# Tokens of four images as one row in tiles of 512, in place of tiles of 448 inside each image

## The diff under test

All 4 images of a core are one row of 12544 tokens, cut into tiles of 512 with 4 chunks of 128. That is 24 whole tiles and a last one of 256 tokens, so `NT` becomes 25. The images end inside tiles 6, 12 and 18 (at token 64, 128 and 192 of the tile). In such a tile `attend` sums the rows of one image, waits for VectorE to take that sum out of `p_a`, and then sums the rows of the next; `query` uses the weights of either image for its rows; `second_norm` is done in two pieces. `PIXELS` keeps the group norm's pieces at 448 pixels, and `PARTS` is set to the new slots. The tail begins at tile 18, in which the third image ends and the fourth begins.

```diff
-TOK = PAIR * S
-CH = 4
-TILE = CH * TOK
-TPI = L // TILE
-NT = B * TPI
+CH = 4
+TOK = 128
+TILE = CH * TOK
+TOKENS = B * L
+NT = -(-TOKENS // TILE)
...
+def images_of(n):
+
+    low, high = TILE * n, TILE * n + width(n)
+    return [(i, max(low, L * i) - low, min(high, L * (i + 1)) - low)
+            for i in range(image_of(low), image_of(high - 1) + 1)]
+
+
+def first_tile(i):
+    return L * i // TILE
+
+
+def last_tile(i):
+    return (L * (i + 1) - 1) // TILE
...
+def sums_before(n):
+
+    return sum(len(images_of(t)) for t in range(min(n, NT)))
...
-TAIL = NT - TPI
+TAIL = first_tile(B - 1)
...
-    (gn_steps("mid", 1), 18, 1),
+    (gn_steps("mid", 1), 15, 1),
     (quads(["back"], 2), 22, 2),
     (stats("mid", 2), 23, 2),
-    (gn_steps("mid", 2), 44, 1),
-    (quads(["back"], 3), 50, 4),
-    (stats("mid", 3), 51, 4),
-    (gn_steps("mid", 3), 76, 1),
+    (gn_steps("mid", 2), 40, 1),
+    (quads(["back"], 3), 44, 3),
+    (stats("mid", 3), 45, 3),
+    (gn_steps("mid", 3), 64, 1),
...
                     pe.wait_ge(s_khat, n + 1)
                     wait(pe, s_norm, done(n + 1 + LAG_A))
-                    wait(pe, s_acc, n)
-                    for k in range(CH):
-                        mm = pe.matmul(p_a, k_hat[:, C * k:C * k + C], kv[:, n % 2, k, C:2 * C],
-                                       start=(k == 0), stop=(k == CH - 1))
-                    mm.then_inc(s_a, 1)
+                    for number, (i, _, _) in enumerate(images_of(n)):
+                        wait(pe, s_acc, sums_before(n) + number)
+                        parts = rows_of(n, i)
+                        for k, low, high in parts:
+                            mm = pe.matmul(p_a, k_hat[low:high, C * k:C * k + C], kv[low:high, n % 2, k, C:2 * C],
+                                           start=(k == parts[0][0]), stop=(k == parts[-1][0]))
+                        mm.then_inc(s_a, 1)
...
-                    wait(pe, s_acc, done(n - LAG_A))
-                    if due(n - LAG_FOLD - 1) and (n - LAG_FOLD - 1) % TPI == TPI - 1:
-                        pe.wait_ge(s_wqa, image(n - LAG_FOLD - 1) + 1)
-                    for k in range(CH):
+                    wait(pe, s_acc, sums_before(n - LAG_A))
+                    for i in ends(n - LAG_FOLD - 1):
+                        pe.wait_ge(s_wqa, i + 1)
+                    for k in range(chunk_count(n)):
...
+                    for number, (i, _, _) in enumerate(images_of(n), start=sums_before(n)):
+                        dve.wait_ge(s_a, number + 1)
+                        wait(dve, s_acc, number)
+                        if n == first_tile(i):
+                            wait(dve, s_abd, i)
+                            dve.tensor_copy(a_acc[:], p_a).then_inc(s_acc, 1)
+                        else:
+                            dve.tensor_tensor(a_acc[:], p_a, a_acc[:], ALU.add).then_inc(s_acc, 1)
+                        if n == last_tile(i):
+                            dve.wait_ge(s_acc, number + 1)
+                            wait(dve, s_wqa_mm, i)
+                            dve.tensor_tensor(a_bd[:], a_acc[:], head_mask, ALU.mult).then_inc(s_abd, 1)
```

More of the change, by code:

```diff
@@ L48, with image_of, width, chunk_count @@
 LN_EPS = 1e-5
-PAIR = 2
-TOK = PAIR * S
-CH = 4
-TILE = CH * TOK
-TPI = L // TILE
-NT = B * TPI
+CH = 4
[3 more added lines that the diff above has]
+NT = -(-TOKENS // TILE)
+TPI = L // TILE
+PAIR = 2
 WP = S // PAIR
 QUADS = WP // CH
+PIXELS = L // QUADS
+def image_of(token):
+    return token // L
+def width(n):
+    return min(TILE, TOKENS - TILE * n)
+def chunk_count(n):
+    return width(n) // TOK
+def halves(n):
+    return chunk_count(n) // 2
+def images_of(n):
[6 more added lines that the diff above has]
+    return (L * (i + 1) - 1) // TILE
+def ends(n):
+    return [i for i in range(B) if last_tile(i) == n]
+def rows_of(n, i):
+    low, high = next((low, high) for image, low, high in images_of(n) if image == i)
+    return [(k, max(low - TOK * k, 0), min(high - TOK * k, TOK)) for k in range(chunk_count(n)) if TOK * k < high and TOK * (k + 1) > low]
+def sums_before(n):
+    return sum(len(images_of(t)) for t in range(min(n, NT)))
 HM = HIDDEN // 128
@@ L122, in stats @@
 def stats(norm, image):
-    return [("stats", norm, image, t) for t in range(TPI)]
+    return [("stats", norm, image, t) for t in range(QUADS)]
 def quads(kinds, image):
@@ L399, in sums_done, with chunk_cols @@
         def sums_done(r):
-            return 2 * done(r + 1) + queried_before(r + LAG_QKV + 1)
+            return sum(halves(n) for n in range(done(r + 1))) + queried_before(r + LAG_QKV + 1)
         def newton_done(r):
             return N_OPS * (r + 1)
-        def image(n):
-            return n // TPI
         def cols(n):
-            return slice(TILE * (n % TPI), TILE * (n % TPI) + TILE)
+            return slice(TILE * n, TILE * n + width(n))
         def chunks(ap):
-            return ap.rearrange("p (k f) -> p k f", k=CH)
+            return ap.rearrange("p (k f) -> p k f", f=C)
+        def chunk_cols(n):
+            return slice(0, C * chunk_count(n))
         def heads(ap):
@@ L532, in _ @@
             for p, (first, end) in enumerate(PIECES):
-                part = slice(TILE * first, TILE * end)
+                part = slice(PIXELS * first, PIXELS * end)
                 sp.dma_start(x1[:, 0, part], x_d[0, :, part]).then_inc(s_load0[p], 16)
@@ L731, in query @@
                                 break
-                    for k in range(CH):
-                        mm = pe.matmul(query_bank(n)[0:TOK, C * k:C * k + C], padded["xn"][:, n % XN_RING, TOK * k:TOK * k + TOK],
-                                       padded["w_qa"][:, image(n) % 2, :], start=True, stop=True)
+                    for i, _, _ in images_of(n):
+                        for k, low, high in rows_of(n, i):
+                            mm = pe.matmul(query_bank(n)[low:high, C * k:C * k + C], padded["xn"][:, n % XN_RING, TOK * k + low:TOK * k + high],
+                                           padded["w_qa"][:, i % 2, :], start=True, stop=True)
                     mm.then_inc(s_qa, 1)
@@ L778, in proj @@
                     proj_bank_free(n)
-                pe.matmul(proj_bank(n)[0:C, 0:TILE], padded["w_p"][:], padded["oT"][:, n % OT_RING], start=not by_scalar(n), stop=True).then_inc(s_proj, 1)
+                w = slice(0, width(n))
+                pe.matmul(proj_bank(n)[0:C, w], padded["w_p"][:], padded["oT"][:, n % OT_RING, w], start=not by_scalar(n), stop=True).then_inc(s_proj, 1)
             def proj_bank_free(n):
@@ L795, in residual @@
                 proj_bank_free(n)
-                pe.matmul(proj_bank(n)[0:C, 0:TILE], ident[0:C, 0:C], x1[:, image(n), cols(n)], start=True, stop=False)
+                pe.matmul(proj_bank(n)[0:C, 0:width(n)], ident[0:C, 0:C], tokens[:, cols(n)], start=True, stop=False)
             for step in OPENING:
@@ L1083, in mid_add @@
                     dve.wait_ge(s_fc2, HM * (n + 1))
-                    xx = x1[:, image(n), cols(n)]
-                    dve.scalar_tensor_tensor(out=xx, in0=p_out[0:C, 0:TILE], scalar=b_2[:, 0:1], in1=xx,
+                    xx = tokens[:, cols(n)]
+                    dve.scalar_tensor_tensor(out=xx, in0=p_out[0:C, 0:width(n)], scalar=b_2[:, 0:1], in1=xx,
                                              op0=ALU.add, op1=ALU.add).then_inc(s_mid, 1)
@@ L1089, in finish @@
                 dve.wait_ge(s_proj, n + 1)
-                xx = x1[:, image(n), cols(n)]
-                dve.tensor_tensor(xx, proj_bank(n)[0:C, 0:TILE], xx, ALU.add).then_inc(s_fin, 1)
+                xx = tokens[:, cols(n)]
+                dve.tensor_tensor(xx, proj_bank(n)[0:C, 0:width(n)], xx, ALU.add).then_inc(s_fin, 1)
             for step in OPENING:
```

158 lines of the change are left out of this document (82 added, 76 removed).

## What the kernel has to compute

```python
def _L0_conv_ref(x, weight, bias, meta_pe):      # a column filter of full height, circular
    x = x + meta_pe
    x_cat = jnp.concatenate([x, x[:, :, :-1, :]], axis=2)
    return conv_general_dilated(x_cat, weight, (1, 1), 'VALID', feature_group_count=96) + bias

def _L1_conv_ref(x, ...):                         # tokens: L = 56*56 = 3136 of each image, C = 96
    xs = transpose(x, (0, 2, 3, 1)).reshape(B, L, C)
    xn = layernorm(xs) * ln_g + ln_b
    mid = silu(xn @ fc1_w + fc1_b) @ fc2_w + fc2_b          # hidden 384
    q, k, v = split(xs @ qkv_w)                             # 8 heads of 12
    q, k = q / norm(q), k / norm(k)
    attn = einsum('bhld,bhle->bhde', k, v)                  # a sum over all tokens of ONE image
    o = 0.5 * v + 1 / pi * einsum('bhld,bhde->bhle', q, attn)
    o = o / norm(o) + mid
    return (o @ proj_w + proj_b) as an image

x = x + _L0_conv_ref(group_norm(x), ...)
x = x + _L1_conv_ref(group_norm(x), ...)
```

## Baseline

| | |
|---|---|
| median of 2 runs | 384.44 us |
| profiled execution, its own time | 382.05 us |
| its span (first to last instruction, slowest core) | 380.3 us |
| spans of the 8 cores | 377.3 to 380.3 us |
| TensorE (matmul) busy | 346.6 us, 91% |
| VectorE busy | 305.9 us, 80% |
| ScalarE busy | 266.4 us, 70% |
| GpSimd busy | 256.2 us, 67% |
| loop of slots, from its first to its last layer-norm statistics | 87.8 to 334.1 us |

### One profiled run, no edit

The page is one execution under the profiler, slowest core; times in us unless marked ns, Lnnn a source line. Parts: engine busy times, 40 slices in busy tenths (PEclk is TensorE's granted clock), DMA queues, the critical chain, the costliest instruction groups (busy, mean ns, idle before and its releaser), DMA issues.

```text
span 380.3 us, 8675 instructions; the slowest of 8 cores (377.3 to 380.3 us)
## 1 busy us (share of the span) xinstructions
PE 346.6 (91%) x2881; PEld 284.4 (75%) x2881; DVE 305.9 (80%) x949; ACT 266.4 (70%) x607; POOL 256.2 (67%) x340
## 2 busy tenths in 40 slices
PE   6697998998999989878999998999999999998895
PEld 2464787886887778767878886888788888887652
DVE  5477567654799889997899999889988787888895
ACT  1178457634887878777878886888788888877252
POOL 8044223002478898878889886888799989997441
PEclk9556799999999999999999999999999999999999
DMA  7998300000000000000000000300000030000016
GB/s 171 233 171 181 80 2 3 2 3 2 2 3 1 1 3 0 2 0 3 0 3 0 3 0 2 120 9 3 1 3 0 3 128 2 0 3 1 2 37 216
DMA packets 3335, 13.26 MB, mean 35 GB/s; under 512 B 1228, under 2 KB 2316, under 8 KB 2604
## 3 DMA queue, kind: packets, MB, share of 16 engines
q1 hardware_dynamic: 3292, 12.72, 14.1%
HBM read 7.91 MB, written 4.82 MB: 33 GB/s over the span
## 4 chain that ended last, share of the span: by engine, by line
PE 61%; DVE 11%; issue 9%; POOL 9%; ACT 5%; DMA 2%; SPq 1%; POOLq 0%; DVEq 0%; ACTq 0%
PE p_out L779 4%; PE p_ch L567 4%; PE p_out L733 4%; PE p_tok L706 3%; PE p_hid L686 3%; PE p_out L686 3%; PE p_out L687 3%; PE p_out L688 3%; PE p_hid L687 3%; PE p_hid L688 3%; PE p_qkv L686 3%; PE p_qkv L688 3%; PE p_qkv L687 3%; PE p_root L640 2%; DMA b<-in_fc_b 2%
## 5 line engine op out<-in xcount | busy, mean ns | idle before, releaser
L461 POOL TENSOR_TENSOR hid_lo<-hid,hid_hi 128x448 fp32r<-128x448 f32 x55 | 62.3, 1150 | 0.7 <-ACT hid_hi L1282 0.5
L1275 ACT ACTIVATE hid<-p_hid,b 128x448 f32<-128x448 f32 x84 | 53.6, 638 | 7.0 <-PE p_hid L688 4.1
L1268 ACT ACTIVATE first<-p_qkv 112x192 f32<-112x192 f32 x112 | 36.7, 328 | 30.3 <-PE p_qkv L688 28.9
L1282 ACT CAST hid_hi<-hid 128x448 fp32r<-128x448 f32 x84 | 48.2, 575 | 6.6 <-PE p_out L688 5.8
L1411 POOL TENSOR_TENSOR ln_r<-ln_ve,pool_k 112x4 f32<-112x4 f32 x28 | 28.2, 1007 | 25.8 <-DVE ln_ve L997 25.3
L1420 POOL TENSOR_TENSOR xn_lo<-xn,xn_hi 96x448 fp32r<-96x448 f32 x28 | 31.8, 1137 | 10.5 <-ACT xn_hi L1252 10.4
L1013 DVE TENSOR_REDUCE ss<-first 112x32 f32<-112x384 f32 x56 | 30.6, 547 | 8.8 <-ACT first L1269 8.8
L1269 ACT COPY first<-p_qkv 112x192 f32<-112x192 f32 x112 | 35.6, 318 | 0.0
L686 PE MATMUL p_qkv<-w_qkv_lo,xn_hi 128*112 128x288 f32 x112 | 35.3, 316 | 0.0
L686 PE MATMUL p_out<-hid_lo,w_2p_hi 128*96 128x448 f32 x84 | 31.4, 374 | 3.3 <-issue 3.3
L567 PE MATMUL p_ch<-idle 128*128 128x512 bf16 x89 | 31.4, 462 | 2.8 <-DMA const<-in_consts 1.6
(11 more groups left out here) (214 smaller groups left out, 1023.4 us busy)
## 6 DMA issues: line engine op xcount, KB each, us to landing
x<-in_x SPq DMA_DIRECT2D x3, 1176.0 KB, 20.7
out<-x SPq DMA_DIRECT2D x3, 1176.0 KB, 6.3
shared<-in_circ SPq DMA_DIRECT2D x2, 1176.0 KB
out<-x SPq DMA_DIRECT2D x7, 168.0 KB, 2.7
x<-in_x SPq DMA_DIRECT2D x3, 336.0 KB, 5.5
...
```

The lines of the kernel that those rows point to most:

```text
L461: ops.tensor_tensor(hid_lo[:, m], hid[:, m], hid_hi[:, m].bitcast(F32), ALU.subtract).then_inc(s_hid_lo[m], 1)
L1268: nc.scalar.activation(sqr[:, k, :], src[0:TOK, 0:2 * C], ACT.Square, scale=ROOT_SCALE)
L1275: nc.scalar.activation(hid[:, m], p_hid[:, 0:TILE], ACT.Silu, bias=b_1[:, m:m + 1]).then_inc(s_silu, 1)
L1282: nc.scalar.copy(hid_hi[:, m], hid[:, m]).then_inc(s_hid_hi, 1)
```

## Measured

Change in run time: -2.7%.

| | before | after |
|---|---|---|
| median of the runs | 384.09 us (10 runs) | 373.31 us (11 runs) |
| ratio, 95% interval | | 0.973 (0.970 to 0.976) |
| profiled execution, its own time | 382.05 us | 374.04 us |
| its span, slowest core | 380.3 us | 371.5 us |
| spans of the 8 cores | 377.3 to 380.3 us | 366.1 to 371.5 us |

The change made the kernel faster by 2.7%. The ratio leaves disturbed runs out, such as one of after at 401.47 us, whose four cores of one die had a lower clock.

A forecast was written before the change was run, and what follows sets the result against it. TensorE was taken to pace slots 10 to 26, VectorE and GpSimd the earlier ones. Stages of 87.8, 90.3, 147.5 and 44.7 gave 370.3 us of span, scaled to 374.3 us; 8-in-10 range 368 to 381.

The forecast's parts named there:

- The price of a whole slot: Late slots without convolution work: TensorE's wider products add 0.87 us, so 8.94 becomes 9.81 us.
- Rivals 1 (10.22): Second regime: waits between engines set the loop, slots grow by the full 1/7 to 10.22 us; 380.0 us, chance 0.15.
- `qkv` bound by its loads: `qkv` on TensorE: weight loads of 128 columns bound it, +16.8 us; 391 us in all, chance 0.03.
- cheap width: Wide TensorE products cost hardly more than narrow ones, 0.33 us less in 14 slots; 369.7 us, chance 0.07.
- The end of an image inside a tile: Tiles 6, 12 and 18: `attend` stops and the copy waits behind the masking; 0.7 us each, 1.0 for the third masking.
- a little for the handshake: Inside `attend` at an image's end: waiting for VectorE to take the first sum, a small part of the 0.7 us each.
- The allowance of 7.8 us for quads and stalls: Slots 10 on: the seven convolution quads of the fourth image and VectorE's stalls mostly stay, +7.8 us as before.
- Stuck time of `a_bd`: Masking at an image's end: VectorE is stuck while GpSimd runs its `hid_lo` pair, 2.6 us where it was 2.32.
- the +0.4 for every slot: Slots 0 to 9: growth of TensorE and GpSimd doesn't fit unpaid, +0.4 us each, +4.0 in all.
- The tail: From the last slot on: -1.0 us to the masking and -0.5 after it, 46.2 becomes 44.7 us.
- rival 3: Image ends, tiles 6, 12 and 18: TensorE's clock falls after longer stops, 8 us lost each; 398 us, chance 0.05.
- Rival 2: First regime: slots also grow from 8.0 to 9.1 us, through GpSimd's `pow`, keys and `hid_lo`; 387 us, chance 0.06.

The follow-up runs named there:

- experiment 3: The changed kernel with an image's last sum written to PSUM, so the masking reads one input from there; 368.44 us, ratio 0.960.
- experiment 5: The changed kernel with three idle matmuls more on TensorE in every slot but the last; 379.75 us, ratio 0.986.
- experiment 7: The changed kernel with one 128 x 448 memset more on GpSimd in each slot, ahead of the keys' norms; 377.85 us, ratio 0.981.
- experiment 11: The changed kernel with GpSimd's two `hid_lo` operations a quarter as wide from the second tile on, part of the computation left out; 367.47 us, ratio 0.956.

## Afterwards

### Why the prediction was right or wrong

The time, 374.3 us forecast and 373.31 measured, is right, and so is the sign. That the two are so close is in part luck: the price of the ends came out 4 us too low, a fall of the clock on the slowest cores was in no term, and an allowance that was too high paid for most of both. The four stages came out at 88.05 (87.8 forecast), 90.19 (90.3), 146.7 (147.5), and 45.0 on six cores, 46.6 on two (44.7). Within the stages some steps missed and made up for each other.

- **What bounds the loop: right.** TensorE is 141.37 of 146.7 us busy. Three matmuls more cost 0.57 a late slot; an addition to VectorE or GpSimd cost 0.
- **The price of a whole slot: right, 0.10 too high.** 9.71 against 9.81. A wide product is spaced 0.23 us in place of 0.20, and the 18 cost 0.43 more (0.48 forecast), `proj` +0.11 (0.12), `query` +0.09 (0.11), the two transposes back +0.07 (0.12), `attend` +0.04 (0). `to_tokens`, for which I had 0.04, stayed at 0.28. Rivals 1 (10.22), 4 (`qkv` bound by its loads; it still takes 0.40 for three) and 5 (cheap width) are out. By an estimate from the spacings that the Trainium skill gives in its page "TensorE: Matmul & The Clock Gate", section "Back-to-back issue gap" (about 81 ns at 128 columns, 131 ns at 512), the width would have cost 0.15 a slot. The trace has 0.43.
- **The end of an image inside a tile: mechanism right in part, size wrong.** This is the term that missed. I had 3.1 us for three ends (slots 8, 14, 20), and the runs with no split show 6.3 in the loop and 0.7 in the tail. Two things were missing from "a little for the handshake": the 1.36 us stop inside `attend`, since VectorE comes to the first sum only behind other steps of its list; and the `query` of a split tile a slot later, which needs weights folded in that slot (0.66 of the 0.95 us by which slot 15 is longer; what makes up the rest is open). The copy behind the stuck masking was as forecast, 0.94 us of wait, and the third masking did meet GpSimd's pair, 0.32 to 2.44 us; slots 20 and 21 gain 1.4 us when it is freed (experiment 3), where I had 1.0.
- **The allowance of 7.8 us for quads and stalls, and the other slots: too high.** Slots 10 to 23 without the split take 141.9 us, where the sum without its split terms gives 145.1. This hid the miss of the ends, and the stage as a whole is off by 0.8.
- **Stuck time of `a_bd`: right in slots 14 and 20, 2.45 and 2.44 against 2.6; in slot 8, for which I had 2.6 too, it was 1.46.** The page "SBUF — State Buffer" of the Trainium skill, section "SBUF: two separate sides", says that of a VectorE operation with two SBUF inputs and a GpSimd operation that reads SBUF the one that starts first holds the shared ports for its whole instruction, and the other is fully blocked. The trace agrees that there is such a block: with one operand in PSUM the masking took 0.25 us beside the same pair. Read as one instruction of GpSimd, its length agrees only in experiment 5 (1.25 us); here 2.45 us spans the pair, 2.48 us for both, and the 3.24 us of experiment 7 span three. What decides how many it is stays open.
- **Slots 0 to 9: sum right, steps off.** Slots 0 to 3 grew by 1.22 (1.6 forecast), slots 4 and 5 together by -0.15 (-0.2), slots 8 and 9 by 1.55 (1.5). Slot 6 grew by 1.13 and slot 7 by -0.11, where 0.4 each was forecast. The step that failed is the +0.4 for every slot: for slot 6 I had taken TensorE's wait of 0.92 us for slack, where it is 0.51 at that slot's end before, of which 0.44 stay even in experiment 11; so my upper end of 0.57 for TensorE's own growth had hardly any slack to go into. The stuck time of `ln_ve` and `hid_lo` was in no term.
- **The tail: right where the clock held.** 45.0 against 44.7. On two cores rival 3 came true in a small form, at a place that I hadn't named, for 1.6 us. "Granted clock 1.00 from slot 0 on", which I had put down as a sign of being right, so failed on these two. At the ends of images core 7 kept its clock, as forecast; core 6 had this behind the first end, in slot 9, which took 11.22 us there and 9.66 on core 7:

```profile
168.00:172.00 4.00, 4.00 (x17) 3.13 (x17) 1.98 (x8) 2.67 (x7) 2.70 (x6) 0.75 0.00 0
```

- **Rival 2** (an early regime of 9.1 a slot, through GpSimd) is out as a whole: freeing GpSimd of most of `hid_lo` gave 1.2 us in ten slots.
